# Running a quantised feed-forward in pairs of batches, with the down products of one pair beside gate and up of the next

### Which function is being tuned?

```python
def _L2_ffn_ref(x, w_gate, w_up, w_down, ln_weight):
    def activation_quant(x):     # per token, 8 bits
        s = 127 / clip(max(abs(x), axis=-1), 1e-5)
        return clip(round(x * s), -128, 127) / s
    def weight_quant(w):         # -1, 0, 1 with one scale
        s = 1 / clip(mean(abs(w)), 1e-5)
        return clip(round(w * s), -1, 1) / s
    def bit_linear(x, w):
        return einsum('bsh,oh->bso', activation_quant(x), weight_quant(w))
    h = silu(bit_linear(x, w_gate)) * bit_linear(x, w_up)      # 1024 hidden columns
    h = rms_norm(h, ln_weight)                                 # mean square over the hidden columns
    return bit_linear(h, w_down)
...
x = x + tanh(g_xattn[2]) * _L2_xattn_ref(layernorm(x), ...)
x = x + tanh(g_ffn[2]) * _L2_ffn_ref(layernorm(x), ...)
x = x + tanh(g_xattn[3]) * _L3_xattn_ref(layernorm(x), ...)
```

### What does the change do?

Each of the four engines now goes over pairs of batches in one loop of five turns. In turn s TensorE makes gate and up of batch 2s, transposes batch 2s-2, makes gate and up of batch 2s+1, transposes 2s-1, and makes the down products of 2s-2 and 2s-1. ScalarE's and VectorE's lists follow that order; scales are made per pair, and the mean of the squares moves from VectorE to GpSimd. The transposes use banks 4 and 5 and the down products banks 6 and 7, so that banks 0 to 3 are left to gate and up; the banks of the next layer's first transposes, keys and values move accordingly. The next layer's first transposes come ahead of the last two down products, and its first values ahead of its second transposes.

```diff
...
-            def rms(h):
-                half = slice(h * PAIRS, (h + 1) * PAIRS)
-                pool.wait_ge(f2_mean, h + 1)
-                nc.gpsimd.tensor_tensor(RR[:, half], SSQ[:, half], NEGHALF[:, half], ALU.pow).then_inc(f2_rms, 1)
-            for b in range(B):
-                if b == B - 2:
-                    rms(0)
-                pool.wait_ge(f2_sq, b + 1)
-                nc.gpsimd.tensor_tensor(H2[:, b, :], H2[:, b, :], LNW[:], ALU.mult).then_inc(f2_weighted, 1)
-            rms(1)
+            for s in range(PAIRS):
+                for b in (2 * s, 2 * s + 1):
+                    pool.wait_ge(f2_sq, b + 1)
+                    nc.gpsimd.tensor_tensor(H2[:, b, :], H2[:, b, :], LNW[:], ALU.mult).then_inc(f2_weighted, 1)
+                pair = slice(2 * s, 2 * s + 2)
+                nc.gpsimd.tensor_scalar(SSQ[:, pair], SSQ[:, pair], 1.0 / HID2, RMS_EPS, ALU.mult, ALU.add).then_inc(f2_mean, 1)
+                pool.wait_ge(f2_mean, s + 1)
+                nc.gpsimd.tensor_tensor(RR[:, pair], SSQ[:, pair], NEGHALF[:, pair], ALU.pow).then_inc(f2_rms, 1)
...
-            integers(lnT_psum, PAIRS * 5, lnT_done, FIRST_HALF, 4)
-            for b in range(B + 1):
-                if b == 1:
-                    integers(lnT_psum, PAIRS * 5, lnT_done, SECOND_HALF, 4)
-                if b % PAIRS == 0 and b < B:
-                    act.wait_ge(f2_scales, b // PAIRS + 1)
-                for j in range(2) if b < B else ():
+            def silu_l2(b):
+                for j in range(2):
                     i = 2 * b + j
                     act.wait_ge(f2_psum, i + 1)
                     if i >= 2:
                         act.wait_ge(f2_h, i - 1)
                     nc.scalar.activation(S2[:, j, :], ps[:, 2 * j, :], ACT.Silu, scale=GSC[:, b:b + 1]).then_inc(f2_silu, 1)
-                if b:
-                    act.wait_ge(f2_h, 2 * b)
-                    if b >= 2:
-                        act.wait_ge(f2_sq, b - 1)
-                    nc.scalar.activation(SQ[:], H2[:, b - 1, :], ACT.Square, accum_out=SSQ[:, b - 1:b]).then_inc(f2_sq, 1)
-            for b in range(B):
+            def square_l2(b):
+                act.wait_ge(f2_h, 2 * b + 2)
+                if b >= 1:
+                    act.wait_ge(f2_sq, b)
+                nc.scalar.activation(SQ[:], H2[:, b, :], ACT.Square, accum_out=SSQ[:, b:b + 1]).then_inc(f2_sq, 1)
+            def hidden_back_l2(b):
                 act.wait_ge(f2_hT_psum, b + 1)
                 if b >= 2:
                     act.wait_ge(f2_down, b - 1)
-                bank = 4 * (b % 2)
-                nc.scalar.activation(HT2[:, b % 2].rearrange("p c t -> p (c t)"), ps[:, bank:bank + 2, :].rearrange("p a n -> p (a n)"),
+                nc.scalar.activation(HT2[:, b % 2].rearrange("p c t -> p (c t)"), ps[:, 4:6, :].rearrange("p a n -> p (a n)"),
                                      ACT.Copy, bias=-MAGIC).then_inc(f2_hT, 1)
+            integers(lnT_psum, PAIRS * 5, lnT_done, FIRST_HALF, 4)
+            for s in range(PAIRS + 1):
+                if s < PAIRS:
+                    if s % 2 == 0:
+                        act.wait_ge(f2_scales, s // 2 + 1)
+                    silu_l2(2 * s)
+                if s == 0:
+                    integers(lnT_psum, PAIRS * 5, lnT_done, SECOND_HALF, 4)
+                else:
+                    hidden_back_l2(2 * s - 2)
+                if s < PAIRS:
+                    square_l2(2 * s)
+                    silu_l2(2 * s + 1)
+                if s:
+                    hidden_back_l2(2 * s - 1)
+                if s < PAIRS:
+                    square_l2(2 * s + 1)
...
-            def mean_square(h):
-                half = slice(h * PAIRS, (h + 1) * PAIRS)
-                dve.wait_ge(f2_sq, PAIRS * (h + 1))
-                nc.vector.tensor_scalar(SSQ[:, half], SSQ[:, half], 1.0 / HID2, RMS_EPS, ALU.mult, ALU.add).then_inc(f2_mean, 1)
-            def scale_h2(h):
-                half = slice(h * PAIRS, (h + 1) * PAIRS)
-                dve.wait_ge(f2_rms, h + 1)
-                dve.wait_ge(f2_amax, PAIRS * (h + 1))
-                link(nc.vector.tensor_tensor(AMH[:, half], AMH[:, half], RR[:, half], ALU.mult))
-                link(nc.vector.tensor_scalar(DEQH[:, half], AMH[:, half], 1e-5, 1.0 / QMAX, ALU.max, ALU.mult))
-                link(nc.vector.reciprocal(INVH[:, half], DEQH[:, half]))
-                link(nc.vector.tensor_tensor(INVH[:, half], INVH[:, half], RR[:, half], ALU.mult))
-                link(nc.vector.tensor_scalar(DSC[:, half], DEQH[:, half], NWC[:, 2:3], TG[:, 6:7], ALU.mult, ALU.mult))
+            def scale_h2(s):
+                pair = slice(2 * s, 2 * s + 2)
+                dve.wait_ge(f2_rms, s + 1)
+                dve.wait_ge(f2_amax, 2 * s + 2)
+                link(nc.vector.tensor_tensor(AMH[:, pair], AMH[:, pair], RR[:, pair], ALU.mult))
+                link(nc.vector.tensor_scalar(DEQH[:, pair], AMH[:, pair], 1e-5, 1.0 / QMAX, ALU.max, ALU.mult))
+                link(nc.vector.reciprocal(INVH[:, pair], DEQH[:, pair]))
+                link(nc.vector.tensor_tensor(INVH[:, pair], INVH[:, pair], RR[:, pair], ALU.mult))
+                link(nc.vector.tensor_scalar(DSC[:, pair], DEQH[:, pair], NWC[:, 2:3], TG[:, 6:7], ALU.mult, ALU.mult))
             def round_h2(b):
                 nc.vector.tensor_scalar(H2[:, b, :], H2[:, b, :], INVH[:, b:b + 1], MAGIC, ALU.mult, ALU.add).then_inc(f2_rounded, 1)
@@ -1533,32 +1538,33 @@
                 dve.wait_ge(f2_weighted, b + 1)
                 nc.vector.tensor_reduce(AMH[:, b:b + 1], H2[:, b, :], AX.X, ALU.max, apply_absolute_value=True).then_inc(f2_amax, 1)
-            for b in range(B):
+            def hidden_l2(b):
                 for j in range(2):
-                    i = 2 * b + j
-                    dve.wait_ge(f2_silu, i + 1)
+                    dve.wait_ge(f2_silu, 2 * b + j + 1)
                     nc.vector.scalar_tensor_tensor(H2[:, b, j * NB:(j + 1) * NB], ps[:, 2 * j + 1, :], USC[:, b:b + 1], S2[:, j, :],
                                                    ALU.mult, ALU.mult).then_inc(f2_h, 1)
-                if b >= 2:
-                    amax_l2(b - 2)
-                if b == PAIRS + 1:
-                    mean_square(0)
-            scale_h2(0)
-            round_h2(0)
-            round_h2(1)
-            amax_l2(B - 2)
-            mean_square(1)
-            round_h2(2)
-            round_h2(3)
-            amax_l2(B - 1)
-            scale_h2(1)
-            for b in range(PAIRS, B):
-                round_h2(b)
-            for b in range(B):
+            def update_l2(b):
                 dve.wait_ge(f2_down, b + 1)
-                update(5, b, ps[:, F2_DOWN[b % 4], 0:C], DSC[:, b:b + 1])
-                if b == B - 2:
+                update(5, b, ps[:, 6 + b % 2, 0:C], DSC[:, b:b + 1])
+            for s in range(PAIRS + 1):
+                if s < PAIRS:
+                    hidden_l2(2 * s)
+                if s:
+                    round_h2(2 * s - 2)
+                    round_h2(2 * s - 1)
+                if s < PAIRS:
+                    hidden_l2(2 * s + 1)
+                    amax_l2(2 * s)
+                else:
                     layer_norm(6, halves=(0,))
+                if s:
+                    update_l2(2 * s - 2)
+                    update_l2(2 * s - 1)
+                if s < PAIRS:
+                    amax_l2(2 * s + 1)
+                    scale_h2(s)
             last_moments(6)
...
             transpose_ln(5, FIRST_HALF, 4, rounded, B)
             pe.wait_ge(w2_tern, 3 * B)
             pe.wait_ge(x_new, 5 * B)
-            for b in range(B):
-                if b == 1:
-                    transpose_ln(5, SECOND_HALF, 4, rounded, B)
+            def gate_up_l2(b):
                 for j in range(2):
                     i = 2 * b + j
                     pe.wait_ge(lnT_done, PAIRS * 5 + b // 2 + 1)
@@ -1968,23 +1973,43 @@
                             last = nc.tensor.matmul(ps[:, 2 * j + m, :], QT[:, k, b * P:(b + 1) * P],
                                                     WT2[:, m, k * HID2 + j * NB:k * HID2 + (j + 1) * NB], start=k == 0, stop=k == KC - 1)
                     last.then_inc(f2_psum, 1)
-            for b in range(B + 1):
-                if b < B:
-                    pe.wait_ge(f2_rounded, b + 1)
-                    if b >= 2:
-                        pe.wait_ge(f2_hT, b - 1)
-                    bank = 4 * (b % 2)
-                    for c in range(HID2 // P):
-                        last = nc.tensor.transpose(ps[:, bank + c // 4, (c % 4) * P:(c % 4 + 1) * P], H2[:, b, c * P:(c + 1) * P], IDENT[:])
-                    last.then_inc(f2_hT_psum, 1)
+            def transpose_h2(b):
+                pe.wait_ge(f2_rounded, b + 1)
                 if b:
                     pe.wait_ge(f2_hT, b)
-                    if b >= 5:
-                        pe.wait_ge(x_new, 5 * B + b - 4)
-                    for c in range(HID2 // P):
```

(52 more changed lines are left out.)

### Where does the old version spend its time?

The page is one execution under the profiler, slowest core; times in us unless marked ns, Lnnn a source line. Parts: engine busy times, 40 slices in busy tenths (PEclk is TensorE's granted clock), DMA queues, the critical chain, the costliest instruction groups (busy, mean ns, idle before and its releaser), DMA issues.

```text
span 713.7 us, 9834 instructions
## 1 busy us (share of the span) xinstructions
PE 605.9 (85%) x3297; PEld 438.8 (61%) x3297; DVE 517.2 (72%) x881; ACT 320.7 (45%) x501; POOL 297.5 (42%) x256
## 2 busy tenths in 40 slices
PE   5988987997688999999999999995798655699547
PEld 3556764554466888888888888873455321667325
DVE  6997768997694656656575657558799679945894
ACT  3754354777333333333334333332576448324223
POOL 4001323223244666565666656642234328210173
PEclk9998999999799999999999999997999979899878
DMA  8810004300205343433424333003000000000001
GB/s 282 302 60 30 1 1 173 150 1 1 90 0 198 105 125 111 148 123 126 125 103 145 126 133 103 29 1 88 1 1 2 0 2 0 1 1 0 1 0 59
DMA packets 26789, 52.59 MB, mean 74 GB/s; under 512 B 3218, under 2 KB 15588, under 8 KB 26372
## 3 DMA queue, kind: packets, MB, share of 16 engines
q1 hardware_dynamic: 26756, 52.17, 21.8%
HBM read 49.40 MB, written 2.76 MB: 73 GB/s over the span
## 4 chain that ended last, share of the span: by engine, by line
PE 59%; DVE 17%; ACT 6%; issue 4%; POOL 2%; POOLq 0%; ACTq 0%; DVEq 0%
PE ps L1862 25%; PE ps L1871 12%; PE ps L1766 3%; PE ps L1730 2%; DVE LN L1112 2%; PE ps L1787 2%; DVE EX L1280 2%; DVE MX L1276 2%; PE ps L1717 2%; ACT EX L914 1%; DVE T L1603 1%; PE ps L1628 1%; PE ps L1978 1%; PE ps L1968 1%; PE ps L2070 1%
## 5 line engine op out<-in xcount | busy, mean ns | idle before, releaser
L709 POOL TENSOR_TENSOR HE<-HE,CE 128x512 f32<-128x512 f32 x64 | 103.6, 1619 | 102.9 <-DVE HE L1391 102.9
L938 ACT ACTIVATE SGE<-ps 128x512 f32<-128x512 f32 x68 | 40.7, 598 | 154.8 <-PE ps L1862 154.8
L1391 DVE TENSOR_TENSOR HE<-SGE,ps 128x512 f32<-128x512 f32 x68 | 46.4, 682 | 84.7 <-ACT SGE L938 84.6
L1862 PE MATMUL ps<-LH,WH 128*128 128x512 f32 x272 | 84.4, 392 | 2.6 <-DVE HE L1391 2.6
L1862 PE MATMUL ps<-LL,WH 128*128 128x512 f32 x272 | 84.5, 392 | 0.0
L1862 PE MATMUL ps<-LH,WL 128*128 128x512 f32 x272 | 84.3, 391 | 0.0
L1397 DVE TENSOR_TENSOR HLE<-HE,HHE 128x512 fp32r<-128x512 f32 x64 | 50.9, 796 | 16.8 <-ACT HHE L945 16.8
L1862 PEld LDWEIGHTS ps<-LH,WH 128*128 128x128 f32 x272 | 51.1, 189 | 14.0 <-issue 3.4
L1862 PEld LDWEIGHTS ps<-LH,WL 128*128 128x128 f32 x272 | 51.6, 190 | 10.9
L1862 PEld LDWEIGHTS ps<-LL,WH 128*128 128x128 f32 x272 | 51.4, 189 | 10.7
L712 POOL TENSOR_TENSOR WL<-RAWE,WH 128x768 fp32r<-128x768 f32 x30 | 56.9, 1896 | 0.0
(11 more groups left out here) (304 smaller groups left out, 1319.6 us busy)
## 6 DMA issues: line engine op xcount, KB each, us to landing
CE<-comb SPq DMA_DIRECT2D x32, 512.0 KB, 4.0
RAWE<-in_moe SPq DMA_DIRECT2D x34, 384.0 KB, 4.5
W2F<-in_w SPq DMA_DIRECT2D x1, 3072.0 KB, 12.2
W2S<-in_w SPq DMA_DIRECT2D x8, 384.0 KB, 4.5
RAWGU<-in_wgu SPq DMA_DIRECT2D x1, 1408.0 KB, 6.4
X<-in_x SPq DMA_DIRECT2D x2, 512.0 KB, 4.0
CTXT<-in_ctxT SPq DMA_DIRECT2D x1, 1024.0 KB, 5.3
CTX<-in_ctx SPq DMA_DIRECT2D x1, 1024.0 KB, 8.5
```

The source lines that it names most:

```text
L709: nc.gpsimd.tensor_tensor(HE[:, g], HE[:, g], CE[:, slot, g * NB:(g + 1) * NB], ALU.mult).then_inc(ce_done, 1)
L938: nc.scalar.activation(SGE[:, q], ps[:, 2 * q, :], ACT.Silu).then_inc(silu_done, 1)
L1391: nc.vector.tensor_tensor(HE[:, q], SGE[:, q], ps[:, 2 * q + 1, :], ALU.mult).then_inc(up_done, 1)
L1862: last = nc.tensor.matmul(ps[:, 2 * q + m, :], w[:, slot, (2 * m + k) * P:(2 * m + k + 1) * P], x[:, k, g * NB:(g + 1) * NB], start=n == 0 ...
```

### How long did it take before?

| what | value |
| --- | --- |
| median of 3 runs (lowest, highest) | 716.67 us (713.86, 719.62) |
| profiled execution, its span | 715.8 us, 713.7 us |
| busy over the span: PE, DVE, ACT, POOL | 85%, 72%, 45%, 42% |
| 577 to 595 us, of 18: PE, DVE, ACT, POOL busy | 13.14, 14.80, 13.33, 6.39 us |
| 595 to 612 us, of 17 | 5.66, 16.42, 9.42, 13.39 us |
| 612 to 627 us, of 15 | 14.76, 12.67, 8.19, 2.26 us |
| granted TensorE clock in these three | 0.89, 0.89, 0.90 |
| maximum (L1534), rounding (L1530), mean of one | 1.22, 0.75 us |
| update, moments (L1186, L1094, L1097), mean of one | 0.48, 0.42, 0.17 us |
| eight transposes (L1978), eight down products (L1985), in the chain | 0.87, 0.87 us |
| accumulator read of the square (L1020) | 0.19 us |
| next layer: first keys (L1997), first values (L2009) begin, in the chain | 630.44, 634.98 us |

### What happened to the run time?

The kernel now needs 2.6% more time.

The changed kernel takes 734.62 us (median of 4 runs, 734.49 to 735.15) against 716.0 us for the kernel before on the same chip: ratio 1.0262, 95% interval 1.0229 to 1.0295, 18.6 us slower. The profiled execution has a span of 733.4 us against 713.7.

A forecast was written before the change was run, and what follows sets the result against it. A four-engine chain closing once per pair was taken to bound the feed-forward: three turns of 14.2 us plus 7 put the last update 17 us later; less 6 won back, net 11 us slower, 727.5 us, range 720 to 735.

The forecast's parts named there:

- 14.8 us of transposes and down products: Second feed-forward: TensorE-bound work behind gate and up, to be hidden under gate and up of the following pair.
- a chain through the scales: Second feed-forward: added chain through four engines, closing once per pair because rounding needs the pair's scales; 13.8 us, 14.2 with hand-overs.
- GpSimd's mean and power: End of the chain between two scalings, behind GpSimd's weighting: mean 0.23 us and power 1.23 us.
- 0.87 us for eight transposes: TensorE's transposes in the chain, after the rounding and ahead of the copy back: 0.87 us.
- a turn 14.2 us: Pair loop, from one scaling to the next: 13.8 us, 14.2 with hand-overs; three turns end at 637.3 us.
- the last pair 7 us: After the three turns: rounding, transposing, down products and updates of the last pair take 7 us more.
- the last update near 644 us: End of the second feed-forward: last update lands near 644 us, 17 us later than before.
- 6 us back: Behind the feed-forward: next layer's first half of keys and values runs before the last normalisation, worth about 6 of 18 us.
- The piece at 626.78 us: Kernel before: taken as the last update, ending a second feed-forward of 47.2 us that starts at 579.61 us.
- Forecast 11 us: Whole kernel: last update 17 us later, about 6 us won back behind it, net 11 us slower.
- first scaling: Pair loop's start: the first pair ends its scaling near 594.7 us, followed by three turns.
- The strongest way to the other side: Pair loop: VectorE never idles, 10 us turns, last update near 632, total about 716 us; within 1%: chance 0.07.

### Why the direction was right and the size too small

The main cause of the 18.6 us is that the pair loop makes a ring of four engines which closes once per pair and in which every engine waits for the others: three turns of 15.2 us on average, in which VectorE works about 9. Two parts of it were separated on the chip. The waits bring TensorE's clock down: with extra products that only keep TensorE busy while it waits, the kernel took 726.15 us instead of 734.62, 8.5 us less. And the second batch of a pair stands behind the preceding pair's round trip: with its gate, up and silu moved ahead of those transposes and copies as well, the kernel took 721.78 us, 4.4 us less again. In the profiled executions the stage from the first transposes of this feed-forward's input to the first scores of the next layer, 20.4 us longer than before, got 8.6 us back by the extra products alone, 7.3 by the order alone and 15.1 by both. The 5.3 us that are left are not explained by an experiment; the turns were still 11.3 us long there, with VectorE busy for about 9.

Point by point:

- **The bound and what is hidden.** The forecast said that 14.8 us of transposes and down products would go under gate and up, and that a chain through the scales would cost more than that. The direction held: the last update moved from 628.86 to 649.51 us.
- **What closes the turn.** The forecast took the chain from one scaling to the next, closed by the scales of the pair. The chain of the profile has that ring. But the scales alone are not what made it long. With maximum and scaling moved one turn later, so that a turn no longer waits for them, the full turns stayed at 14.9 and 15.8 us and the kernel at 732.76 us. VectorE waits mostly for the silu of the second batch: 13.6 us in the three turns, against 4.0 for GpSimd's weighting. At the end of the ring the forecast had GpSimd's mean and power, 1.46 us; the chain has VectorE's maximum there, 1.23, and the power on two columns took 0.70, not 1.23. Whether the scales cost part of the last 5.3 us, no run shows.
- **The step that failed: TensorE's durations.** The forecast took 0.87 us for eight transposes from the stage before, where TensorE was fed (clock 0.89 to 0.90), gave a turn 14.2 us and the last pair 7 us, and so set the last update near 644 us. In the new loop TensorE is idle 6.8 us ahead of the first transposes, comes back at a granted clock of 0.52 (595.6 to 601.0 us, the lower level of 1.2 GHz), and takes 1.97 us for eight transposes and 3.36 for gate and up. In two of the three turns the chain then ran through these gate and up products, which the forecast had left out of it. Three turns took 45.6 us instead of 42.6, and from the last scaling to the last update it was 10.4 us instead of about 7 (6.7 up to its 644). At full clock, with the extra products, the same spans took 40.3 and 6.8 us: the forecast's sum was close to that of a chip at full clock. The kernel before had a row that shows the price: right ahead of its gate and up, eight transposes of the same shape came after 7.0 us of idle and took 1.97 us. The Trainium skill's page "TensorE: Matmul & The Clock Gate", section "HAM oscillation — how this bites in real kernels", describes a loop in which the wait between two bursts of products throttles TensorE again in every turn; the trace agrees, with 0.78, 0.88 and 0.76 for the three turns and 1.00 once the waits were filled.
- **What was to come back behind the stage.** The forecast gave 6 us back, as the next layer's first keys and values run under the last normalisation. From the last update to the first scores it took 16.3 us before (628.86 to 645.16) and 15.5 after (649.51 to 665.04): 0.8 us. TensorE has about 15 us of keys, values and transposes in that stretch in either order. Before, the first keys began at 630.44 us, 1.6 us after the last update had begun; there was little idle time to fill.
- **An anchor.** The piece at 626.78 us that the forecast took for the last update is batch 6's; the last batch's is at 628.86 us. That made the old stage 2.1 us too short.
- **The sum.** Forecast 11 us; 18.6 measured, and 19.9 in the traces at the first scores (665.04 against 645.16). Taken apart: first scaling 1.2 us earlier than forecast (593.5 against 594.7), turns 3.0 more, drain 3.7 more, 5.2 less won back, the anchor 2.1 less; together 8.6 us, most of the 8.9 between 11 and 19.9.
- **The strongest way to the other side** was that VectorE never idles and a turn takes 10 us. Its work per turn was indeed 8.8 to 9.2 us; but it is a list run in order, and it idled 17.6 us in the three turns at two waits. Even with order and clock mended a turn stayed at 11.3 us and the kernel 0.9% slower than before.

### What carries over to other kernels?

Before two phases are interleaved, follow one whole turn of the new loop through every engine's list, in order, and see where it closes; the busiest engine's work is only the lower bound of a turn. When the new loop makes TensorE wait in each turn (5.2 to 6.8 us here), price its products at the lower clock, from rows where it had waited (1.97 us for eight transposes, in the kernel before), not from the fed phase that the loop replaces (0.87). Filling those waits with products that nothing reads is a cheap way to measure what the clock costs.

### What did the runs show of the hardware?

- TensorE's clock cost 8.5 us here without any more work for it: its eight transposes took 1.97 us at the lower level and 1.11 us in the chain once it had been kept busy.
- VectorE's operations on 128x2 elements took 2.20 us (tensor_scalar) and 2.06 us (tensor_tensor) when GpSimd's 128x1024 weighting began just before them, and 0.16 to 0.17 us otherwise; they ended with the weighting. VectorE's maximum over 1024 columns ran beside that weighting in its usual 1.22 us (in the kernel before at 590.37 us, with a weighting from 590.65), and a reciprocal on 128x2 in 0.17 (627.77 us with the scales later, with a weighting from 627.67). The Trainium skill's page "SBUF — State Buffer", section "Who interferes with whom", says that VectorE and GpSimd share one pair of ports that is held for a whole instruction, and that tensor_scalar and a tensor_tensor with both inputs in SBUF can be locked out by it while a reduction cannot; these rows agree. In the kernel with the scales made one turn later this put about 2 us into the scaling of each full turn.
